# An expert FFN whose top-2 weights are multiplied into the hidden activations ahead of the down matmuls, in an eight-core audio transformer

## The chip, the cores and the metric

The kernel runs on all 8 cores of one Trainium2 chip, one program with its own part of the batch on each. A core has TensorE (PE; its weight loads, PEld, run beside its matmuls), VectorE (DVE), ScalarE (ACT), GpSimd (POOL) and the DMA queues that SyncE (SP) issues. The metric is the device time of the slowest core in microseconds.

## What is computed

64 samples of 8192 values go through a convolutional tokenizer with a small attention, then through four residual blocks: a linear attention (L0 attn), a causal attention with a top-2 expert FFN (L0 ffn), a causal ReLU attention (L1 attn) and a second expert FFN (L1 ffn). Each sample ends as 128 tokens of 64 channels. The change is in the experts of L0 ffn:

```python
h = h + _L0_attn_ref(_layernorm(h), ...)
h = h + _L0_ffn_ref(_layernorm(h), ...)
h = h + _L1_attn_ref(_layernorm(h), ...)
h = h + _L1_ffn_ref(_layernorm(h), ...)
# in _L0_ffn_ref, with x the rows after its attention (8 experts, hidden width 170, top 2):
flat = _rmsnorm(x, ln2_w).reshape(-1, Cx)
probs = jax.nn.softmax(flat @ router_w.T, axis=-1)
tp, ti = jax.lax.top_k(probs, TOPK)
tp = tp / (jnp.sum(tp, axis=-1, keepdims=True) + 1e-09)
weights = jnp.sum(tp[..., None] * jax.nn.one_hot(ti, NE, dtype=flat.dtype), axis=1)
for e in range(NE):
    hh = jax.nn.silu(flat @ w1[e].T) * (flat @ w3[e].T)
    out = out + weights[:, e:e + 1] * (hh @ w2[e].T)
```

## The kernel before

A core holds 8 samples in two streams, u1 and u0 (names end in `_1`, `_0`; the page leaves the number out), of 4 samples each (q = 0 to 3), that is 512 tokens a stream. Each stream has four PSUM banks of 128x512 floats. Both streams run the same program. u1 is ahead. What comes after what on each engine is written out by hand: each engine's stream is a Python generator, and `weave` takes turns between u0 and u1 (and a third generator of weight preparation) by a string of digits in `ORDER`. Engines wait for each other with semaphores only. `keep_warm` (L661) puts a counted number of matmuls on zeros into the PE queue (`KEEP_WARM`).

The stages of one stream are: tokenizer (to about 42 us of the trace), attention of L0 ffn, experts of L0 ffn, ReLU attention of L1 (transposes L880, projections L886 and L887, scores L894, values L902), and the second experts (L944, L959).

In the experts of L0 ffn all 8 experts are computed for all tokens. The hidden width 170 is 128 plus 42, and three experts' remainders share a tile, so there are NJ = 11 tiles of 128 rows. For tile j PE makes two banks, each with two matmuls 128x512 (the high and the low part of the weights, L847), ACT makes the silu of the first bank (L1078), and DVE multiplies it with the second bank into `hh` (L1461, 128x512; the page calls the buffer hidden). The three banks 0 to 2 are used in turn. The 8 router scores of each token come from L651; DVE ranks them and makes the 128x8 weights a sample (lines L1199 to L1236), with an exp on ACT (`exps`, L990), which stands behind the silus.

The down matmuls (`down`, L868 and L871) come when all 11 tiles are there. Here `hh` is the stationary operand, and a bank gets the 64 output channels of 8 experts side by side for the 128 tokens of one sample. DVE multiplies that bank by the weights (`weigh`, L1262, 128x512) and adds over 8 experts and the residual (`total`, L1269, from 576 to 64 values), sample by sample. Then comes the layer norm of L1 (`begin_norm`, L1166 to L1182; its inverse root on POOL, L592).

## Time and profile before

| | us |
|---|---|
| median of 3 runs | 155.0 (154.78 to 155.06) |
| the profiled execution | 154.79 |
| its span, core 0, the slowest | 153.0 |
| spans of the other cores | 150.3 to 152.1 |
| busy: PE, PEld, DVE, ACT, POOL | 139.6, 102.1, 110.9, 62.4, 55.5 |

The profiled execution's own time is 1.8 us over the span of its slowest core; the rest lies outside the first and last instruction. Matmuls of the PE are pipelined, so that a group's busy time is longer than the pitch at which its instructions follow each other; the chain of work that ended last gives the pitch. An f32 matmul appears as two instructions on PE and two weight loads; one on operands marked fp32r as one of each.

### The profile page before, as it was taken

What the parts mean: (1) busy time and instruction counts of PE and PEld (TensorE: products, weight loads), DVE (VectorE), ACT (ScalarE), POOL (GpSimd) and SP (SyncE); (2) the same over time, 40 slices, a digit from 0 to 9 for tenths busy, and PEclk for the clock granted to TensorE, in tenths of its full rate; (3) what the DMA queues carried; (4) which work ended last, traced back from release to release, by engine and by line L of the source; (5) the groups of instructions that cost most, each with busy time, mean ns of one, the idle gap of its engine ahead of it and who ended that gap; (6) DMA issues with size and microseconds to landing.
All of it is one profiled execution on the core that took longest, in us unless ns stands there. A gap on an engine that the chain in (4) does not pass through costs nothing.

```text
span 153.0 us, 2464 instructions; the slowest of 8 cores (150.3 to 153.0 us)
## 1 busy us (share of the span) xinstructions
PE 139.6 (91%) x864; PEld 102.1 (67%) x864; DVE 110.9 (72%) x306; ACT 62.4 (41%) x139; POOL 55.5 (36%) x100
## 2 busy tenths in 40 slices
PE   6998989996589879998999999999999999999990
PEld 2344436564266349845797679989779998887980
DVE  0393465888876769757548896789878797497994
ACT  3110386452014255524875574242765003737510
POOL 4451400225537394864000600015070331434772
PEclk9999999999968999869999999999999999999999
DMA  7899970000000000000000000000000000000002
GB/s 118 187 325 302 315 262 30 0 0 2 0 0 0 4 0 2 2 0 4 0 0 0 0 4 2 0 0 0 0 0 4 0 4 0 0 2 0 4 0 69
DMA packets 2364, 6.29 MB, mean 41 GB/s; under 512 B 1264, under 2 KB 1392, under 8 KB 2096
## 3 DMA queue, kind: packets, MB, share of 16 engines
q1 hardware_dynamic: 2352, 6.13, 14.2%
q8 instruction: 7, 0.11, 0.3%
q14 instruction: 5, 0.04, 0.1%
HBM read 5.87 MB, written 0.26 MB: 40 GB/s over the span
## 4 chain that ended last, share of the span: by engine, by line
PE 70%; DVE 21%; issue 3%; ACT 3%; DVEq 0%
PE PS L847 14%; PE PS L871 8%; PE PS L868 5%; PE PS L661 4%; PE PS L811 4%; PE PS L764 3%; PE PS L621 3%; DVE h1raw L1138 3%; PE PS L790 3%; PE PS L674 3%; PE PS L959 2%; PE PS L800 2%; PE PS L944 2%; PE PS L894 2%; PE PS L651 2%
## 5 line engine op out<-in xcount | busy, mean ns | idle before, releaser
L661 PE MATMUL PS<-zeros 128*128 128x512 bf16 x74 | 20.4, 381 | 0.0
L847 PE MATMUL PS<-FT,w13h 128*128 128x512 f32 x44 | 19.3, 438 | 0.0
L1461 DVE TENSOR_TENSOR hidden<-PS,gates 128x512 f32<-128x512 f32 x22 | 15.2, 689 | 4.1 <-ACT gates L1078 3.0
L1078 ACT ACTIVATE gates<-PS 128x512 f32<-128x512 f32 x22 | 13.2, 598 | 10.9 <-PE PS L847 10.8
L847 PE MATMUL PS<-FT,w13l 128*128 128x512 f32 x44 | 17.3, 394 | 0.0
L871 PEld LDWEIGHTS PS<-pack_moe,hidden 128*128 128x128 f32 x128 | 17.0, 191 | 0.0
L871 PE MATMUL PS<-pack_moe,hidden 128*128 128x64 f32 x128 | 16.9, 265 | 0.0
L1262 DVE TENSOR_TENSOR combined<-PS,WT 128x512 f32<-128x512 f32 x16 | 10.8, 688 | 2.8 <-PE PS L871 2.3
L868 PE MATMUL PS<-pack_moe,hidden 128*128 128x192 f32 (+1 forms) x48 | 12.0, 332 | 0.0
L661 PEld LDWEIGHTS PS<-zeros 128*128 128x128 bf16 x74 | 7.2, 103 | 5.6 <-issue 1.9
L847 PEld LDWEIGHTS PS<-FT,w13h 128*128 128x128 f32 x44 | 8.3, 190 | 3.4 <-issue 0.9
L539 POOL TENSOR_TENSOR rstd<-var,neg_half 128x2 f32<-128x2 f32 (+1 forms) x6 | 5.2, 872 | 14.3 <-DVE var L1182 9.8
L592 POOL TENSOR_TENSOR rstd<-var,neg_half 128x2 f32<-128x2 f32 x4 | 3.5, 874 | 18.0 <-DVE var L1182 18.0
L847 PEld LDWEIGHTS PS<-FT,w13l 128*128 128x128 f32 x44 | 8.3, 189 | 0.8
L959 PEld LDWEIGHTS PS<-pack_moe,hidden 128*128 128x128 f32 x64 | 8.4, 192 | 0.4
L959 PE MATMUL PS<-pack_moe,hidden 128*128 128x128 f32 x64 | 8.4, 274 | 0.0
L811 PEld LDWEIGHTS PS<-va,hidden 128*128 128x128 f32 x64 | 8.0, 191 | 0.2
L1421 DVE TENSOR_REDUCE nmx<-PS 128x4 f32<-128x512 f32 x8 | 5.5, 686 | 3.5 <-PE PS L790 3.5
L868 PEld LDWEIGHTS PS<-pack_moe,hidden 128*128 128x128 f32 x48 | 7.6, 192 | 0.6 <-DVE hidden L1461 0.2
L1054 ACT ACTIVATE hidden<-hidden 128x512 f32<-128x512 f32 x8 | 5.0, 628 | 7.2 <-DVE hidden L1425 7.1
L532 POOL TENSOR_TENSOR combined<-combined 128x256 f32<-128x256 f32 (+2 forms) x12 | 6.4, 530 | 3.9 <-DVE combined L1262 3.5
L811 PE MATMUL PS<-va,hidden 128*128 128x17 f32 x64 | 7.7, 253 | 0.0
(228 smaller groups left out, 309.5 us busy)
## 6 DMA issues: line engine op xcount, KB each, us to landing
pack_moe<-moe SPq DMA_DIRECT2D x1, 1952.0 KB, 18.2
pack_att<-att SPq DMA_DIRECT2D x1, 1034.5 KB, 12.5
xw<-xtaps SPq DMA_DIRECT2D x4, 192.0 KB, 4.6
pack_const<-const SPq DMA_DIRECT2D x1, 546.0 KB, 9.2
pack_moe<-moe SPq DMA_DIRECT2D x1, 512.0 KB, 18.7
pack_tok<-tok SPq DMA_DIRECT2D x1, 386.0 KB, 7.4
pack_conv<-conv SPq DMA_DIRECT2D x1, 384.0 KB, 6.2
out<-hidden SPq DMA_DIRECT2D x4, 64.0 KB, 1.7
```

The costliest lines, as they stand in the source:

```text
L532: c.mark(P.tensor_tensor(tmp[u][:, q, :, 0:n], tmp[u][:, q, :, 0:n], tmp[u][:, q, :, n:2 * n], ALU.add))
L539: P.tensor_tensor(rstd[n][u][:, r], var[n][u][:, r], neg_half[:, r], ALU.pow).then_inc(rstd_ready[u], 1)
L661: T.matmul(bank(u, n), zeros[:, 0:128], zeros[:, :], start=True, stop=True)
L811: ins = T.matmul(bank(u, 0)[:, at:at + VW], pT[s % 2][u][:, h, :], va[u][:, s, h // (NH // NKV), :], start=True, stop=True)
L847: ins = T.matmul(bank(u, k % 3), w[:, j, n, :].bitcast(F32R), FT[u][:, :, :].bitcast(F32R), start=(m == 0), stop=(m == 1))
L868: T.matmul(o[:, :, es[0]:es[-1] + 1], hh[u][:, NE + t, q * NT:(q + 1) * NT], w2r[:, t, :, 0:len(es)], start=True, stop=False)
L871: ins = T.matmul(o[:, :, e], hh[u][:, e, q * NT:(q + 1) * NT], w2[:, e, :], start=False, stop=(e == es[-1]))
L959: ins = T.matmul(by_expert(o)[:, :, 2 * j:2 * j + 2], gg[u][:, j, q * NT:(q + 1) * NT], gw2[:, j, :, :], start=False, stop=(j == NK - 1))
L1078: A.activation(sa[j % 3][u][:, :], bank(u, 2 * j % 3), ACT.Silu).then_inc(act_ready[u], 1)
L1262: V.tensor_tensor(tmp[u][:, q, :, 0:NE], o.rearrange("p (c e) -> p c e", e=NE), WT[k - 1][u][:, q, :].unsqueeze(1).broadcast_to([128, C, N ...
L1421: V.tensor_reduce(out=nmx[u][:, s, :], in_=scores, axis=AX, op=ALU.max, negate=True)\
L1461: V.tensor_tensor(hh[u][:, j, :], bank(u, (2 * j + 1) % 3), sa[j % 3][u][:, :], ALU.mult)\
```

## The change

The down matmuls of L0 ffn are turned round. The stationary operand is now the expert's 128x64 weight tile, the moving one all 512 columns of `hh` tile j. The 11 tiles of a stream add up in one PSUM bank (bank 3), in two halves: an even one goes to partitions 0 to 63, an odd one to 64 to 127. For this the top-2 weights have to be in `hh` already, with tokens along the free axis. So they are split in a high and a low part (`wsplit`), turned by 4 transposes into 16 rows of 512 tokens (`turn_weights`), copied to SBUF (`wrow`), and spread by one matmul a tile over 128 partitions (`cast`, 16 rows deep, into the next of the three banks). For tiles 0 to 4, ACT copies the bank to SBUF and POOL multiplies it in; for 5 to 10, DVE multiplies it in straight from PSUM (`scale`). The two halves are then copied by ACT (`part`), added by matmuls with a folded identity, four a stream, and added to the residual by DVE. `weigh` and `total` fall away for L0 ffn and stay for the second experts. The exp for the router moves ahead of the silus. A small pack `pick` (16 partitions) is loaded, and `moe0` gets 384 columns narrower. Casts and downs stand between the ups in one list, `STEPS`. All `ORDER` strings and `KEEP_WARM` counts (74 matmuls on zeros before, 78 now) are new, and some semaphores are merged.

```diff
-ROUTED = 3
+SCALED_BY_POOL = 5
+STEPS = ("U0 U1 U2 U3 U4 T U5 W0 U6 W5 W1 U7 W6 W2 U8 W7 D5 D0 W3 U9 W8 D6 D1 W4 U10 W9 D7 D2 W10 D8 D3 D9 D4 D10").split()
...
+DOWN = [int(step[1:]) for step in STEPS if step[0] == "D"]
...
-    "402454134010000000430",
-    "021034226340340000113",
+    "401375014634110223000",
+    "022044036210211000120",
...
-    "moe0": [("w13", NJ * 2 * 128), ("w2", NE * C), ("w2r", (NJ - NE) * RT * C)],
+    "moe0": [("w13", NJ * 2 * 128), ("w2", NE * C), ("w2r", (NJ - NE) * C)],
+    "pick": [("sel", NE + (NJ - NE) * 128)],
...
-                P.tensor_tensor(tmp[u][:, :, :, NE], H2[u][:, :, :], x2[u][:, :, :], ALU.add)\
+                P.tensor_tensor(H4[u][:, :, :], H2[u][:, :, :], x2[u][:, :, :], ALU.add)\
                     .then_inc(residual_ready[u], 1)
+
+                for i in range(SCALED_BY_POOL):
+                    yield
+                    pool.wait_ge(rows_ready[u], i + 2)
+                    pool.wait_ge(hh_ready[u], GATED["gate", i])
+                    P.tensor_tensor(hh[u][:, i, :], hh[u][:, i, :], wcast[u][i % HB], ALU.mult).then_inc(pool_done[u], 1)
...
+                route(u, 3, W["frouter"])
...
+                def up(j):
...
+                def turn_weights():
+                    yield
+                    pe.wait_ge(weights_ready[u], 1)
+                    for q in range(HB):
+                        ins = T.transpose(bank(u, 3)[0:2 * NE, q * NT:(q + 1) * NT],
+                                          wsplit[u][:, q, :, :].rearrange("p a b -> p (a b)"), W["ident"])
+                    ins.then_inc(router_mm[u], 1)
+
+                def cast(i):
+                    yield
+                    if CAST[i] == 0:
+                        pe.wait_ge(rows_ready[u], 1)
+                        pe.wait_ge(act_prep, 1)
+                    if i < NE:
+                        pick = sel[:, i:i + 1].broadcast_to([2 * NE, 128])
+                    else:
+                        pick = sel[:, NE + (i - NE) * 128:NE + (i - NE + 1) * 128]
+                    T.matmul(slot(("w", i)), pick.bitcast(F32R), wrow[u][:, :].bitcast(F32R), start=True, stop=True)\
+                        .then_inc(cast_mm[u], 1)
...
-                def down(q):
...
-                    o = by_expert(bank(u, (3, 0)[q % 2]))
-                    for t in range(NJ - NE):
...
+                def down(j):
+                    k = DOWN.index(j)
+                    if k % 2 == 0:
+                        yield
+                    if k == 0:
+                        pe.wait_ge(rows_ready[u], 1)
+                    if j < SCALED_BY_POOL:
+                        pe.wait_ge(pool_done[u], j + 1)
+                    else:
+                        pe.wait_ge(hh_ready[u], GATED["scale", j])
+                    ins = T.matmul(bank(u, 3)[64 * (k % 2):64 * (k % 2) + 64, :], w2[:, j, :] if j < NE else w2r[:, j - NE, :],
+                                   hh[u][:, j, :], start=(k < 2), stop=(k >= NJ - 2))
+                    if k == NJ - 1:
+                        ins.then_inc(down_mm[u], 1)
...
+                for p in range(PR):
+                    yield
+                    pe.wait_ge(rows_ready[u], SCALED_BY_POOL + p + 2)
+                    for n in range(2):
+                        q = 2 * p + n
+                        ins = T.matmul(bank(u, (0, 3)[p])[:, n * C:(n + 1) * C], part[u][:, q * NT:(q + 1) * NT], W["fold"],
+                                       start=True, stop=True)
...
-                yield from down(0)
-                yield from down(1)
-                yield from down(2)
...
-                yield from down(3)
...
+                yield
+                exps(u)
                 for j in range(NJ):
                     yield
                     act.wait_ge(up_mm[u], 2 * j + 1)
                     if j >= 3:
-                        act.wait_ge(hh_ready[u], j - 2)
-                    A.activation(sa[j % 3][u][:, :], bank(u, 2 * j % 3), ACT.Silu).then_inc(act_ready[u], 1)
-                yield
-                exps(u)
-
-                act.wait_ge(ublk_zeroed, 1)
+                        act.wait_ge(hh_ready[u], GATED["gate", j - 3])
+                    A.activation(sa[j % 3][u][:, :], bank(u, SLOT["a", j] % 3), ACT.Silu).then_inc(act_ready[u], 1)
+                    if j == 4:
+                        yield
+                        act.wait_ge(router_mm[u], 2)
+                        act.wait_ge(residual_ready[u], 1)
+                        A.activation(wrow[u][:, :].bitcast(F32R), bank(u, 3)[0:2 * NE, :], ACT.Copy).then_inc(rows_ready[u], 1)
+                    if 5 <= j < 5 + SCALED_BY_POOL:
+                        yield
+                        i = j - 5
+                        act.wait_ge(cast_mm[u], CAST[i] + 1)
+                        if i >= HB:
+                            act.wait_ge(pool_done[u], i - HB + 1)
+                        A.activation(wcast[u][i % HB], bank(u, SLOT["w", i] % 3), ACT.Copy).then_inc(rows_ready[u], 1)
+
+                for p in range(PR):
+                    yield
+                    act.wait_ge(down_mm[u], 1)
+                    r = slice(2 * p * NT, 2 * (p + 1) * NT)
+                    A.activation(part[u][:, r], bank(u, 3)[:, r], ACT.Copy).then_inc(rows_ready[u], 1)
...
+                c.mark(V.tensor_tensor(wsplit[u][:, :, 0, :].bitcast(F32R), picked[u][:, :, :], wide(den[3][u][:, :], NE),
+                                       ALU.mult))
+                yield
+                c.wait()
+                V.tensor_tensor(wsplit[u][:, :, 1, :], WT[0][u][:, :, :], wsplit[u][:, :, 0, :], ALU.subtract)\
...
+                def scale(i):
...
+                    V.tensor_tensor(hh[u][:, i, :], hh[u][:, i, :], bank(u, SLOT["w", i] % 3), ALU.mult)\
...
-                    weigh(u, q, 1, bank(u, (3, 0)[q % 2]))
-                    yield
-                    c.mark(total(u, q, 1, H4[u]))
-                    if q % 2 == 1:
-                        yield
-                        yield from begin_norm(u, c, 1, q // 2, H4[u])
...
+                    dve.wait_ge(down_mm[u], p + 2)
+                    dve.wait_ge(residual_ready[u], 1)
+                    c.mark(V.tensor_tensor(H4[u][:, r, :], H4[u][:, r, :],
+                                           bank(u, (0, 3)[p])[:, 0:2 * C].rearrange("p (a c) -> p a c", a=2), ALU.add))
+                    yield
+                    yield from begin_norm(u, c, 1, p, H4[u])
```

The new order shows best at three places. In all of them L880 is L847 of before, L902 a cast and L915 a down of the new kind.

On PE, in the middle of the expert stage, before: u1's old downs with u0's ups between them.

```order
L868 MATMUL PS<-pack_moe0,hidden_1 128x64x2
L871 MATMUL PS<-pack_moe0,hidden_1 128x64 x2
L847 MATMUL PS<-FT_0,w13h 128x512
L847 MATMUL PS<-FT_0,w13l 128x512
L868 MATMUL PS<-pack_moe0,hidden_1 128x64x3
L871 MATMUL PS<-pack_moe0,hidden_1 128x64 x3
```

The same place on PE in the change.

```order
L880 MATMUL PS<-FT_0,w13l 128x512
L902 MATMUL PS<-wrow_1,sel 128x512
L880 MATMUL PS<-FT_0,w13h 128x512
L880 MATMUL PS<-FT_0,w13l 128x512
L902 MATMUL PS<-wrow_0,sel 128x512
L915 MATMUL PS<-hidden_1,pack_moe0 64x512 x2
L902 MATMUL PS<-wrow_0,sel 128x512
L880 MATMUL PS<-FT_0,w13h 128x512
```

Both streams are in the same stage now, and instructions of full height (L880), of 16 rows (L902) and of 64 output partitions (L915) follow each other.

On PE, at the end of u0's downs, before: what follows them is the second experts of u1 (fhl_1, L944) and the ReLU attention of u0 alone.

```order
L871 MATMUL PS<-pack_moe0,hidden_0 128x64 x2
L646 MATMUL PS<-pack_const,fhl_1 128x128 x2
L661 MATMUL PS<-zeros 128x512
L646 MATMUL PS<-pack_const,fhl_1 128x128 x2
L661 MATMUL PS<-zeros 128x512 x3
L886 MATMUL PS<-gates_0,wqk2 128x128
L887 MATMUL PS<-wvo,gates_0 128x128
L944 MATMUL PS<-FT_1,gw1h 128x256
```

The end of u0's downs on PE in the change (L942, L948, L949, L956, L964 are L880, L886, L887, L894, L902 of before, L935 is the addition of the halves).

```order
L915 MATMUL PS<-hidden_0,pack_moe0 64x512 x5
L956 MATMUL PS<-ublk_1,gates_1 128x256
L948 MATMUL PS<-gates_1,wqk2 128x128
L949 MATMUL PS<-wvo,gates_1 128x128
L935 MATMUL PS<-pack_const,gates_0 128x64 x4
L956 MATMUL PS<-ublk_1,gates_1 128x256
L964 MATMUL PS<-gates_1 128x64 x4
L684 MATMUL PS<-zeros 128x512
L942 MATMUL PS<-pack_const,gates_0 128x128
```

u1's scores and values, which stood ahead of u0's downs before, stand behind them now, and u0's follow at once.

On DVE, the same place, before: the last sample of u0 and its norm, with u1 already at the ranking of the second router (largest_1).

```order
L1510 TENSOR_TENSOR fhl_1<-hidden_1,fhl_1 128x2x64
L1262 TENSOR_TENSOR combined_0<-PS,WT0_0 128x64x8
L1269 TENSOR_REDUCE H4_0<-combined_0 128x64
L1166 BN_STATS stats1_0<-H4_0 128x6 x2
L1171 BN_AGGR mv1_0<-stats1_0 128x2 x2
L1176 TENSOR_TENSOR gates_0<-H4_0,mv1_0 128x128
L1182 TENSOR_SCALAR var1_0<-mv1_0 128x2
L1485 SCALAR_TENSOR_TENSOR gates_0<-PS,pack_const 128x256
L1199 TENSOR_REDUCE largest_1<-PS 128x4
```

The same place on DVE in the change (L1544 gate, L1550 scale, L1572 addition to the residual, L1580 mask of the scores, L1590 end of the ReLU attention).

```order
L1544 TENSOR_TENSOR hidden_0<-PS,gates_0 128x512
L1550 TENSOR_TENSOR hidden_0<-hidden_0,PS 128x512 x2
L1580 SCALAR_TENSOR_TENSOR gates_1<-PS,pack_const 128x256
L1636 CAST b2s<-xw 32x512
L1572 TENSOR_TENSOR H4_0<-H4_0,PS 128x128
L1247 BN_STATS stats1_0<-H4_0 128x6 x2
L1252 BN_AGGR mv1_0<-stats1_0 128x2 x2
L1580 SCALAR_TENSOR_TENSOR gates_1<-PS,pack_const 128x256
L1590 SCALAR_TENSOR_TENSOR hidden_1<-PS,rstd1_1,H4_1 128x64 x2
```

`weigh` and `total` are gone, and u1's mask, its end of the ReLU attention and all behind it stand after u0's last scales.

## Rows read from the trace of the kernel before

**Rows 1.** Page, head and part 1: busy us, share of span, instructions.
```profile
span 153.0 us, 2464 instructions; the slowest of 8 cores (150.3 to 153.0 us)
PE 139.6 (91%) x864; PEld 102.1 (67%) x864; DVE 110.9 (72%) x306; ACT 62.4 (41%) x139; POOL 55.5 (36%) x100
```

**Rows 2.** Busy time by stretch: expert stage, tail, and a stretch at low clock.
```profile
core 0: us, PE busy (x) PEld busy (x) DVE busy (x) ACT busy (x) POOL busy (x), PEclk, DMA share, GB/s
75.50:127.40 51.90, 51.88 (x338) 45.12 (x338) 40.81 (x112) 22.77 (x42) 11.33 (x18) 1.00 0.00 1
127.40:153.00 25.60, 21.15 (x160) 18.66 (x158) 19.29 (x64) 11.18 (x31) 11.60 (x24) 1.00 0.05 11
...
42.40:46.90 4.50, 4.44 (x14) 3.18 (x15) 2.67 (x7) 0.38 (x1) 2.34 (x3) 0.63 0.00 0
```

**Rows 3.** Chain that ended last, in order: start, us, engine, what.
```profile
12.93 2.87 PE PS L674 x12
...
78.44 0.80 PE PS L811 x8
...
89.93 1.89 PE PS L847 x8
...
119.20 0.38 PE PS L868 x2
119.58 0.61 PE PS L871 x6
120.20 0.38 PE PS L868 x2
120.58 0.61 PE PS L871 x6
121.19 0.28 PE PS L868 x2
121.47 0.39 PE PS L871 x4
121.86 0.38 PE PS L868 x2
```

**Rows 4.** Instructions in time, PE and its loads, 24.3 to 26 us.
```profile
25.12 0.66 PE L712 MATMUL PS<-hidden 128*64 128x128 f32 x8
...
24.36 0.52 PEld L695 LDWEIGHTS PS<-hidden 32*128 32x128 f32 x8 [0.17 <-issue]
...
25.71 0.33 PEld L661 LDWEIGHTS PS<-zeros 128*128 128x128 bf16 x3 [0.17 <-issue]
```

**Rows 5.** Groups by line and shape, 75.5 to 127.4 us.
```profile
line engine op names shapes xcount | busy us, mean ns | idle before us <-releasers
L871 PEld LDWEIGHTS PS<-pack_moe,hidden 128*128 128x128 f32 x128 | 17.0, 191 | 0.0
L1461 DVE TENSOR_TENSOR hidden<-PS,gates 128x512 f32<-128x512 f32 x22 | 15.2, 689 | 4.1 <-ACT gates L1078 3.0 <-PE PS L847 0.7
L1078 ACT ACTIVATE gates<-PS 128x512 f32<-128x512 f32 x22 | 13.2, 598 | 10.9 <-PE PS L847 10.8
...
L990 ACT ACT_TABLE_LOAD x2 | 2.6, 1283 | 0.0
```

**Rows 6.** Instructions in time on DVE, at three places.
```profile
116.20 0.47 DVE L1495 SCALAR_TENSOR_TENSOR hidden<-PS,rstd,H 128x64 f32<-128x64 f32 x2
...
128.13 0.75 DVE L1269 TENSOR_REDUCE H<-combined 128x64 f32<-128x576 f32 x1
...
133.42 0.47 DVE L1495 SCALAR_TENSOR_TENSOR hidden<-PS,rstd,H 128x64 f32<-128x64 f32 x2
...
138.67 0.29 DVE L1510 TENSOR_TENSOR fhl<-hidden,fhl 128x128 f32<-128x128 f32 x1
```

**Rows 7.** Waits of DVE in the tail: total us, times, longest.
```profile
DVE largest L1199 <- PE PS L651: 1.8, 2, 0.9
DVE gates L1485 <- PE PS L894: 1.3, 2, 0.8
```

**Rows 8.** Groups by line and shape, whole trace.
```profile
L512 POOL TENSOR_TENSOR w13l<-pack_moe,w13h 128x512 fp32r<-128x512 f32 x5 | 6.3, 1268 | 0.3
```

More of the change, by code:

```diff
@@ L49 @@
 POOLED = 2
-ROUTED = 3
+SCALED_BY_POOL = 5
+STEPS = ("U0 U1 U2 U3 U4 T U5 W0 U6 W5 W1 U7 W6 W2 U8 W7 D5 D0 W3 U9 W8 D6 D1 W4 U10 W9 D7 D2 W10 D8 D3 D9 D4 D10").split()
+SLOTS = [(kind, int(n)) for step in STEPS if step[0] in "UW" for kind, n in
+         ((("a", step[1:]), ("b", step[1:])) if step[0] == "U" else (("w", step[1:]),))]
+SLOT = {what: n for n, what in enumerate(SLOTS)}
+CAST = {n: k for k, n in enumerate(n for kind, n in SLOTS if kind == "w")}
+DOWN = [int(step[1:]) for step in STEPS if step[0] == "D"]
+GATED = [(kind, n) for j in range(NJ) for kind, n in (("gate", j), ("scale", j - 1)) if kind == "gate" or n >= SCALED_BY_POOL]
+GATED = {what: n + 1 for n, what in enumerate(GATED + [("scale", NJ - 1)])}
 BLOCK = 32
@@ L313, in build @@
         tmp = [t[:, :].rearrange("p (b c e) -> p b c e", b=HB, c=C) for t in combined]
+        wcast = [[t[:, b * TOK:(b + 1) * TOK] for b in range(HB)] for t in combined]
+        sel = sb("sel", [2 * NE, NE + (NJ - NE) * 128])
+        wsplit = sbs("wsplit", [128, HB, 2, NE])
+        wrow = sbs("wrow", [2 * NE, TOK])
+        part = at(gates, 4, 2, "p t -> p t")
         H4 = sbs("H4", [128, HB, C])
@@ L434, in _ @@
                 sp.dma_start(xs[r:r + TAPS * 2 * B, at:at + HALF // 4], xtaps[n]).then_inc(x_in[n], 16)
-            for name in ("conv2", "tok", "const", "att", "moe0", "moe1"):
+            for name in ("conv2", "tok", "const", "att", "pick", "moe0", "moe1"):
                 load(name)
@@ L831, in stream, with slot @@
                 yield
-                for j in range(NJ):
+                pe.wait_ge(FT_ready[u], 1)
+                route(u, 3, W["frouter"])
+                def slot(what):
+                    k = SLOT[what]
+                    if k >= 3:
+                        kind, n = SLOTS[k - 3]
+                        if kind == "a":
+                            pe.wait_ge(act_ready[u], n + 1)
+                        elif kind == "b":
+                            pe.wait_ge(hh_ready[u], GATED["gate", n])
+                        elif n < SCALED_BY_POOL:
+                            pe.wait_ge(rows_ready[u], n + 2)
+                        else:
+                            pe.wait_ge(hh_ready[u], GATED["scale", n])
+                    return bank(u, k % 3)
+                def up(j):
                     yield
-                    if j == 0:
-                        pe.wait_ge(FT_ready[u], 1)
                     if j % W13_TILES == 0:
@@ new lines, in stream @@
+                for step in STEPS:
+                    if step[0] == "U":
+                        yield from up(int(step[1:]))
+                    elif step[0] == "W":
+                        yield from cast(int(step[1:]))
+                    elif step[0] == "D":
+                        yield from down(int(step[1:]))
+                    else:
+                        yield from turn_weights()
+                for p in range(PR):
[5 more added lines that the diff above has]
+                                       start=True, stop=True)
```

180 lines of the change are left out of this document (90 added, 90 removed).

## The prediction

> **What bounds the kernel now.** I read the page's first part first: PE is busy 91% of the span, DVE 72%, ACT and POOL about 40% [rows 1]. A share says little about a kernel with several stages, so the second view is the busy time by stretch [rows 2]. The experts of L0 ffn, from the first up (75.5 us) to the last old down (127.4 us), take 51.9 us, and PE is busy in all of it, at full clock. The tail from there takes 25.6 us; PE is busy 21.2 and DVE 19.3 of it. The third view is the chain that ended last [rows 3]. In the expert stage it is made of PE work alone, so there it is the pitch of PE's instructions that counts. One old down (a sample) is the six rows from 119.20 to the next one's start at 121.86, so 2.66 us, and 8 of them cost 21.3 us. In the tail it goes back and forth between PE, ACT and DVE, and ends in DVE and the stores, 2.0 us behind DVE's last instruction.
>
> So I add up three pieces: what comes before the first up, the expert stage by PE's work, and the tail by DVE's.
>
> **Before the first up: +1.3 us.** In the kernel before, u1's ups begin while u0 is still in its attention. One of the pieces left over is the group of value matmuls at 78.44, 0.80 us [rows 3]. Two of these, one group of transposes, and u0's last turn and projection now stand ahead of the first up: 1.6 and some 1.2, so 2.8 us of PE. Against that, u0's queries are turned before u1's second scores now, so u0 runs closer behind u1, and I take back about half. The bounds: +2.8 if PE is full there, and -1.7 if the low clock between 42.4 and 46.9 (0.63 of full in the mean, so 4.5 x 0.37 lost [rows 2]) does not come back with the new places of the matmuls on zeros. The first up is then at 76.8 us. The loads of `pick` and the narrower `moe0` I cost at nothing: the DMA is quiet long before 75 us.
>
> **The expert stage: 51.9 becomes 49.7, so -2.2 us.** Removed are the 8 old downs. PE's work in the new stage, up to u0's last down, is:
> - 88 up matmuls at the pitch of 1.89/8 = 0.236 us [rows 3]: 20.8.
> - 22 casts, of the same length and type: 5.2.
> - 22 new downs of 512 columns in f32, in pairs on the two column halves, and a lone one a stream: 12 steps. The nearest row is the six 512-column matmuls in f32 that run as pairs on two row halves: 2.87 us for 3 steps, with the entry [rows 3]. Less 0.2 for the entry, that is 0.89 a step: 10.7.
> - transposes, a router, the first half of the additions and u1's first projections: some 34 small instructions at 0.61/6 = 0.10 [rows 3]: 3.5.
> Together that is 40.2 us. That column halves run side by side can be read from L712, whose output has 64 partitions: eight instructions in 0.66 us, where two of 128 columns at full width took 0.28 (so eight would take 1.1) [rows 3, 4].
>
> What the count of columns leaves out is the change of shape. Where PE goes from full height to 32 rows, and from 64 output partitions back to full width, its loader stands idle for 0.17 us each time, with no semaphore to wait for [rows 4]. In the new order casts (16 rows), new downs (64 output partitions) and turned weights stand between the ups. I counted 41 such changes in the order up to u0's last down: 41 x 0.17 = 7.0 us, so 47.2. The Trainium skill (TensorEngine Tiling (Array Packing), Key Properties) says that a change of tiling mode drains TensorE. The trace agrees, and its 0.17 us is what I use; a reader of the gain from packing alone would leave the 7.0 us out and come to 151.9 us.
>
> To this I add waits. Before, the stage holds few, since old downs fill them: silu waits show up on ACT and DVE, not on PE [rows 5]. The new stage has u1 alone for its first five banks, with three banks and a silu of 0.6 and a gate of 0.69 behind each pair [rows 5]. The exps now stand among the silus, and u0's costs two table loads of 1.28 [rows 5] in the ACT queue ahead of silus for which the ups wait. I take 2.5 us. So 49.7, and the last down ends at 126.5.
>
> DVE loses 8 weighings and 8 totals (0.69 and 0.75) and gains 12 scalings of 0.69 [rows 5, 6], four small additions and four small instructions for the split weights; it was busy 40.8 of 51.9 us and has room. ACT gains ten copies of 0.6, two for `wrow` and four for `part`, 9 us on 22.8. POOL gains ten multiplications of 128x512, at 1.27 each [rows 8]: 12.7 us on 11.3. All hide beside PE; if POOL's cover went, the new downs of tiles 0 to 4 would wait, which is in the slow rival below.
>
> **The tail: 25.6 becomes 30.6, so +5.0 us.** Before, the streams are half a stage apart. u1's ReLU attention ran beside u0's ups, and its end and split on DVE run from 116.20 on beside u0's old downs [rows 6]. In the new order all of this stands behind u0's last scaling. The same 24 instructions for u0 are those between 133.42 and 138.67 that are not the router's [rows 6]; their durations add up to 4.6 us. To them come two masks (0.84), the norm of u0's first pair (1.0) and a cast (0.66): 7.1. The last weighing and total go (1.4), and two additions of 0.3 come: 19.3 + 6.3 = 25.6 us of DVE in the tail, and 2.0 behind it. Before, DVE stood idle for 25.6 - 19.3 - 2.0 = 4.3 us there, 3.1 of them for two results of PE each [rows 7]. With two streams at the same point some of this is filled and some comes back, since both wait for the same kind of result. Bounds: +2.0 if all idle time is filled, +6.3 if none. I take 3.0 left, so 30.6.
>
> **The sum.** 154.8 + 1.3 - 2.2 + 5.0 = 158.9 us, made against the profiled execution (154.79; its span of 153.0 and 1.8 around it). The median is 0.2 higher, which changes nothing here.
>
> **The rivals.**
> Drains cost nothing. PE often waits for a bank, a silu or POOL in this stage anyway, and a drain beside such a wait is free. For it: DVE, ACT and POOL all have more to do, so waits will be there. Against it: the waits stand at ups, and half of the changes of shape are in the rows of casts and downs at the end of the stage, where the inputs are ready. It decides if PE's waits without drains are over 7.0 us in all; then the drains sit in them, and with waits of 2.5 beside the work it is 158.9 - 7.0 = 151.9 us, faster than before. 17%.
> A full tail. If the second stream fills nearly all idle time of DVE, the tail is 27.6 and the time 155.9. For it: both streams have independent work; against it: ranking, norm and split are chains in which each instruction waits for the last. 12%.
> Chains set the expert stage. A cast needs ranking, split, transposes and a copy; a tile takes three banks in turn instead of two; POOL's 1.27 us a tile comes behind an ACT copy. If waits are 6.5 instead of 2.5, it is 162.9. 13%.
> The halves don't run side by side. Then ten steps of two take twice as long, 10 x 0.86 = 8.6 us, so 167.5. L712 speaks against it [rows 4]. 5%. The Trainium skill (TensorE: Matmul & The Clock Gate, What overlaps and what doesn't) says that weight loads overlap running matmuls only in another row group, and both halves here use all rows. By that rule the four loads of a step would lie bare, which would come out near this rival. The loads of L712 do not follow it, so it gets no chance of its own.
>
> **How the numbers follow.** The forecast as worked out, 156.5 to 161.5, has 53%. A measurement of this kernel can tell about 0.2% (0.3 us) from no change. Faster by more are the first rival, a small part of the second and the case in which the low clock goes away: 24%. Within 0.2%: 5%. Slower: 71%. The range of 151.0 to 163.0 us leaves out the last rival, the upper part of the third and a part of the first, about 15 to 20%.
>
> **What would show it.** In the profile of the changed kernel: the first up near 76.8 us; the loader idle by issue at casts and new downs, about 7 us over 41 places; a step of two new downs at 0.86 to 0.89 us in the chain; the last new down near 126.5; DVE busy about 25.6 us in the tail and the tail near 30.6. The forecast is wrong if the loader's idle time at changes of shape is small or lies beside semaphore waits, if the stage is under 45 us, or if the tail stays near 26.

## The result and the profile after

The changed kernel takes 164.8 us (164.4 to 165.4, four runs) against 154.9, a ratio of 1.065, interval 1.061 to 1.068. The direction was as forecast; the time is 5.9 us above the forecast and outside its range. The profiled execution took 164.42; the span of its slowest core, core 7, is 162.6, so the same 1.8 us lie outside it. Some executions of a kernel are slower, with one die at a lower clock; the ratios, and the times in the table of new orders, are of the others. The head of the page and part 1, beside [rows 1]:

```profile
span 162.6 us, 2358 instructions; the slowest of 8 cores (159.3 to 162.6 us)
PE 145.9 (90%) x782; PEld 90.9 (56%) x782; DVE 110.1 (68%) x310; ACT 69.0 (42%) x155; POOL 67.3 (41%) x110
```

Again the shares say little. The busy time by stretch does, beside [rows 2]: the expert stage, the tail, and a stretch at the lower clock that this core did not have before.

```profile
core 7: us, PE busy (x) PEld busy (x) DVE busy (x) ACT busy (x) POOL busy (x), PEclk, DMA share, GB/s
82.40:131.10 48.70, 47.26 (x191) 25.25 (x190) 32.76 (x82) 25.26 (x47) 19.46 (x22) 1.00 0.00 1
131.10:162.60 31.50, 25.62 (x184) 22.09 (x184) 24.00 (x95) 12.80 (x36) 15.20 (x31) 0.97 0.04 9
...
54.80:58.20 3.40, 3.40 (x12) 1.84 (x11) 0.72 (x2) 1.39 (x3) 3.40 (x4) 0.50 0.01 2
```

| us | before | forecast | measured |
|---|---|---|---|
| first up at | 75.5 | 76.8 | 82.4 |
| expert stage | 51.9 | 49.7 | 48.7 |
| tail | 25.6 | 30.6 | 31.5 |
| outside the span | 1.8 | 1.8 | 1.8 |

Stage and tail are each within 1 us of the sum, and the same within 0.1 us on all eight cores. **The whole miss stands ahead of the first up: +6.9 us, where the sum had +1.3.**

The chain that ended last, from the middle of the expert stage (start, us, what), is PE work alone, as in [rows 3]:

```profile
106.36 0.42 PE PS L902
106.78 0.66 PE PS L880 x2
107.44 0.42 PE PS L902
107.86 1.01 PE PS L915 x4
...
112.64 1.87 PE PS L915 x8
...
119.29 3.58 PE PS L915 x14
```

A lone cast and the two ups behind it take 1.08 us, where three matmuls at 0.236 would take 0.71: 0.37 for going down to 16 rows and back. Downs grow by 0.86 us for four instructions (two tiles, one on each column half): 1.01 for four, 1.87 for eight, and 3.58 for the 14 instructions of seven tiles. PE's loader in this stage (busy us and mean ns, then its idle time and what ended it) shows the changes of shape as idle time that no semaphore ends, as `<-issue` in [rows 4]:

```profile
L880 PEld LDWEIGHTS PS<-FT,w13h 128*128 128x128 f32 x44 | 8.3, 188 | 6.5 <-issue 3.2 <-ACT gates L1143 2.0 <-DVE hidden L1544 0.2
L902 PEld LDWEIGHTS PS<-wrow,sel 16*128 16x128 f32 x22 | 3.6, 181 | 7.7 <-issue 7.2 <-ACT combined L1155 0.4
L915 PEld LDWEIGHTS PS<-hidden,pack_moe 128*64 128x64 f32 x44 | 2.9, 136 | 4.9 <-issue 4.5 <-DVE hidden L1550 0.3
```

By issue the loader stands idle for 3.2 + 7.2 + 4.5 = 14.9 us in these rows. That is not yet what the changes of shape cost, since a loader can be idle beside a matmul that runs.

What stands ahead of the first up is best read on cores whose clock fell only once, near 42 us. The cores of one execution don't reach a place at the same time, so the time is taken from a matmul that all have, the first turn of `combined` (L639, L662 in the change). Before, core 1 has its clock fall once; PE's instructions in time (group's busy time, wait before it):

```profile
42.77 0.44 PE L639 MATMUL PS<-pack_const,combined 128*128 128x128 f32 x2 [2.22 <-DVE combined L1394]
...
72.82 0.66 PE L646 MATMUL PS<-pack_const,fhl 128*128 128x128 f32 x4 [0.37 <-DVE fhl L1451]
73.32 0.60 PE L800 MATMUL PS<-pack_const,hidden 128*128 128x128 f32 x4
73.75 0.96 PE L811 MATMUL PS<-va,hidden 128*128 128x17 f32 x8
74.56 0.48 PE L847 MATMUL PS<-FT,w13h 128*128 128x512 f32 x1
```

After, that is core 2 (L823, L834, L846, L674 are L800, L811, L823, L651 of before):

```profile
41.88 0.69 PE L662 MATMUL PS<-pack_const,combined 128*128 128x128 f32 x2 [3.30 <-DVE combined L1480]
...
72.36 0.63 PE L823 MATMUL PS<-pack_const,hidden 128*128 128x128 f32 x4
72.82 1.92 PE L834 MATMUL PS<-va,hidden 128*128 128x17 f32 x16
...
76.83 0.66 PE L669 MATMUL PS<-pack_const,fhl 128*128 128x128 f32 x4 [0.63 <-DVE fhl L1537]
...
77.54 0.61 PE L846 MATMUL PS<-pack_att,gates 128*128 128x128 f32 x4
...
78.20 1.03 PE L674 MATMUL PS<-pack_att,FT 128*128 128x8 f32 x8
79.09 0.48 PE L880 MATMUL PS<-FT,w13h 128*128 128x512 f32 x1
```

From that turn to the first up it is 31.8 us before and 37.2 now: +5.4 with the same clock. Other such cores give the same, 31.8 on five cores before, 37.1 to 37.3 on five now. Over the whole stretch ahead of the first up, the trace has 64 value instructions, not 48; 32 transposes of scores, not 28; 8 output projections, not 4; 12 turns of rows (L662), not 10; and 8 router instructions, which before stood behind the first ups. At their pitches that is 1.6 + 0.5 + 0.4 + 0.3 + 0.9 = 3.7 us of PE. There are four more matmuls on zeros as well, 0.9 us at 0.22 each; the rows for this stretch, before and now:

```profile
L661 PE MATMUL PS<-zeros 128*128 128x512 bf16 x23 | 6.5, 384 | 0.0
...
L684 PE MATMUL PS<-zeros 128*128 128x512 bf16 x27 | 9.0, 431 | 0.0
```

PE is idle for 3.3 us of the stretch instead of 2.4, 0.6 of it ahead of L669. With 3.7, 0.9 and 0.8 the 5.4 is accounted for.

The rest lies on the slowest cores, core 0 before and core 7 now:

```profile
42.46 0.44 PE L639 MATMUL PS<-pack_const,combined 128*128 128x128 f32 x2 [2.22 <-DVE combined L1394]
...
43.17 0.44 PE L662 MATMUL PS<-pack_const,combined 128*128 128x128 f32 x2 [3.30 <-DVE combined L1480]
```

Core 7 is 0.7 us later already at this turn. Both have a second stretch at 1.2 GHz ahead of the first up, core 0 at 64 us before, core 7 at 54.8 us now, and need 33.1 and 39.2 us to the first up. So the second stretch costs 1.3 us before and 2.0 now, net 0.7. In the change cores 0 and 4 have such further stretches too (at 53 to 55 us, core 4 at 77 as well), and their first ups are at 81.8 and 81.9. **The 6.9 us are 5.4 of order at the same clock, 0.7 of clock, and 0.7 from ahead of 42 us.**

One more thing stands there. POOL now splits two weight tiles (L526, L529) at 75.8 to 79.8 us, and DVE's instructions beside it are stretched. DVE in time:

```profile
75.91 0.81 DVE L1531 TENSOR_TENSOR gates<-gates,rms 128x256 f32<-128x256 f32 x1 [1.13 <-POOL rms L599]
76.75 1.24 DVE L1534 CAST fhl<-gates 128x256 fp32r<-128x256 f32 x1
...
78.74 1.35 DVE L1537 TENSOR_TENSOR fhl<-gates,fhl 128x256 f32<-128x256 f32 x1
```

On the same core the three took 0.42, 0.29 and 0.43 us before, at 70.5 to 71.7 us, with no POOL instruction beside them. Of this stretching, what PE waits for is at most the 0.6 us ahead of L669.

### The profile page after: what moved, and what is told of

It is laid out like the page before. It is cut to its first block, busy times and chain, and to the rows that moved or that the text cites. A ratio compares the mean times of both kernels' runs of the same rounds, so it can differ in the third digit from the quotient of the medians.

```text
span 162.6 us, 2358 instructions; the slowest of 8 cores (159.3 to 162.6 us)
## 1 busy us (share of the span) xinstructions
PE 145.9 (90%) x782; PEld 90.9 (56%) x782; DVE 110.1 (68%) x310; ACT 69.0 (42%) x155; POOL 67.3 (41%) x110
## 4 chain that ended last, share of the span: by engine, by line
PE 70%; DVE 19%; ACT 7%; issue 3%; DVEq 0%; ACTq 0%
PE PS L880 13%; PE PS L915 7%; PE PS L902 5%; PE PS L684 5%; PE PS L834 4%; PE PS L1017 3%; PE PS L787 3%; PE PS L644 3%; PE PS L823 3%; DVE h1raw L1219 3%; PE PS L813 3%; PE PS L697 2%; PE PS L956 2%; DVE hidden L1363 2%; PE PS L669 1%
## 5 line engine op out<-in xcount | busy, mean ns | idle before, releaser
L609 POOL TENSOR_TENSOR hidden<-hidden,combined 128x512 f32<-128x512 f32 x10 | 12.6, 1274 | 25.2 <-ACT combined L1155 25.2
L684 PE MATMUL PS<-zeros 128*128 128x512 bf16 x78 | 22.6, 398 | 0.0
L1544 DVE TENSOR_TENSOR hidden<-PS,gates 128x512 f32<-128x512 f32 x22 | 14.8, 686 | 8.7 <-ACT gates L1143 5.9
L880 PE MATMUL PS<-FT,w13h 128*128 128x512 f32 x44 | 19.1, 435 | 1.4 <-ACT gates L1143 1.4
L880 PE MATMUL PS<-FT,w13l 128*128 128x512 f32 x44 | 17.3, 394 | 0.0
L1143 ACT ACTIVATE gates<-PS 128x512 f32<-128x512 f32 x22 | 12.3, 594 | 3.4 <-PE PS L880 3.3
L880 PEld LDWEIGHTS PS<-FT,w13h 128*128 128x128 f32 x44 | 8.3, 188 | 6.5 <-issue 3.2
L915 PE MATMUL PS<-hidden,pack_moe 128*64 128x512 f32 x44 | 11.6, 606 | 0.0
L684 PEld LDWEIGHTS PS<-zeros 128*128 128x128 bf16 x78 | 7.8, 106 | 6.1 <-issue 2.0
L902 PE MATMUL PS<-wrow,sel 16*128 16x512 f32 x22 | 9.6, 470 | 0.0
L1155 ACT ACTIVATE combined<-PS 128x512 f32<-128x512 f32 x10 | 5.8, 596 | 7.5 <-PE PS L902 7.5
L880 PEld LDWEIGHTS PS<-FT,w13l 128*128 128x128 f32 x44 | 8.3, 189 | 1.0
L1017 PEld LDWEIGHTS PS<-pack_moe,hidden 128*128 128x128 f32 x64 | 8.5, 192 | 0.3
L834 PEld LDWEIGHTS PS<-va,hidden 128*128 128x128 f32 x64 | 7.9, 191 | 0.2
L902 PEld LDWEIGHTS PS<-wrow,sel 16*128 16x128 f32 x22 | 3.6, 181 | 7.7 <-issue 7.2
L1550 DVE TENSOR_TENSOR hidden<-hidden,PS 128x512 f32<-128x512 f32 x12 | 7.8, 680 | 0.1
L834 PE MATMUL PS<-va,hidden 128*128 128x17 f32 x64 | 7.7, 256 | 0.0
```

The lines of the kernel that those rows point to most:

```text
L609: P.tensor_tensor(hh[u][:, i, :], hh[u][:, i, :], wcast[u][i % HB], ALU.mult).then_inc(pool_done[u], 1)
L684: T.matmul(bank(u, n), zeros[:, 0:128], zeros[:, :], start=True, stop=True)
L834: ins = T.matmul(bank(u, 0)[:, at:at + VW], pT[s % 2][u][:, h, :], va[u][:, s, h // (NH // NKV), :], start=True, stop=True)
L880: ins = T.matmul(o, w[:, j, n, :].bitcast(F32R), FT[u][:, :, :].bitcast(F32R), start=(m == 0), stop=(m == 1))
L902: T.matmul(slot(("w", i)), pick.bitcast(F32R), wrow[u][:, :].bitcast(F32R), start=True, stop=True)\
L915: ins = T.matmul(bank(u, 3)[64 * (k % 2):64 * (k % 2) + 64, :], w2[:, j, :] if j < NE else w2r[:, j - NE, :], hh[u][:, j, :], start=(k < 2 ...
```

## Experiments

The theories at the start: (A) the changes of shape cost the stage some 4 to 8 us; (B) the miss ahead of the first up comes from the new order, by its PE work and the clock; (C) it comes from POOL's splits beside DVE; (D) the new experts' start costs time whatever the order. Each run was timed beside the kernel before, which took 154.8 us each time.

**Casts at full height.** The 16 rows of `sel` and `wrow` are padded with zeros to 128. What is computed is the same, and no cast changes the shape.

```diff
-        sel = sb("sel", [2 * NE, NE + (NJ - NE) * 128])
+        sel = sb("sel", [128, NE + (NJ - NE) * 128])
-        wrow = sbs("wrow", [2 * NE, TOK])
+        wrow = sbs("wrow", [128, TOK])
-                        pick = sel[:, i:i + 1].broadcast_to([2 * NE, 128])
+                        pick = sel[:, i:i + 1].broadcast_to([128, 128])
```

> The changed kernel with its 22 casts at full height: the pick and the turned weights stand in tiles of 128 rows whose rows from 16 on are zero, so a cast no longer changes the shape of TensorE's work. Nothing else moves; the result is the same. Theory A (the changes of shape are on the path): in the trace of the change a cast that stands alone between ups has a pitch of 0.42 us where an up matmul has 0.24, and the two ups behind it 0.66 where two otherwise take 0.47, so about 0.37 us per place where casts stand between ups; some 16 such places: the expert stage is 4 to 6 us shorter (48.7 to about 43.5) and the time falls from 164.8 to about 160. Theory B (the idle time lies beside waits, drains cost nothing): under 1 us. The first up stays at 82.4 us in both.

Measured: 160.4 us (ratio 1.033, 1.025 to 1.042), 4.5 below the changed kernel. The stage is 44.7 us instead of 48.7 on every core, the tail the same 31.5. The chain:

```profile
103.19 0.92 PE PS L882 x4
104.10 0.23 PE PS L904
104.34 0.46 PE PS L882 x2
```

A cast and two ups are 0.69 us now: the 0.37 is gone, and it was on the path. A is shown for the casts. The loader's idle time by issue in the three rows falls from 14.9 us to 7.2, for 4.0 us of time: about half of it had been hidden.

**Downs at full width too.** As the run before, with each down 128 columns wide into all 128 partitions (the upper half isn't used), one after the other.

```diff
-                    ins = T.matmul(bank(u, 3)[64 * (k % 2):64 * (k % 2) + 64, :], w2[:, j, :] if j < NE else w2r[:, j - NE, :],
-                                   hh[u][:, j, :], start=(k < 2), stop=(k >= NJ - 2))
+                    ins = T.matmul(bank(u, 3), packs["moe0"][:, j * C:j * C + 128], hh[u][:, j, :],
+                                   start=(k == 0), stop=(k == NJ - 1))
```

> As e1_tall_casts, and the new downs at full width as well: the stationary operand is 128 columns wide (the expert's 64 and the 64 behind them in the pack, whose results fall into partitions 64 to 127 and are multiplied by zeros in the addition), all eleven tiles add up in the same place, with no column halves. No change of shape is left in downs. Theory A: two downs one behind the other cost 2 x 0.43 = 0.86 us, what a step of two halves cost, so the downs themselves cost the same; 7 groups of downs lose 0.2 to 0.35 us each: 1.5 to 2.5 us less than e1_tall_casts, some 158. Theory B: no difference to e1_tall_casts (under 0.5 us). If the halves had given a real gain by running side by side, this run is slower than e1_tall_casts by up to 5 us.

Measured: 167.2 us (1.081, 1.076 to 1.087), its stage 51.2 against 44.7. Neither theory gave this, and it is more than the 5 us named last. I had taken 0.43 us for a down, but that is one of its two f32 instructions. The chain has the reason:

```profile
110.13 3.43 PE PS L917 x8
...
118.28 6.01 PE PS L917 x14
```

Eight instructions take 3.43 us where halves take 1.87. Two tiles on two halves take the 0.86 us of one tile at full width, so the halves do run side by side. That is 22 against 12 steps, so 8.6 us more, where the stage grew by 6.5. The 2.1 between them I put down to the changes of shape at the downs; it is a remainder, and no run shows it by itself.

**POOL's splits earlier.** Two of its weight steps moved ahead of the attention's end.

```diff
-    "gpsimd": "222222222111010011100222020112222100001102212021010111111001000100110100111111000100000",
+    "gpsimd": "222222222111010011100222020222211100001102212021010111111001000100110100111111000100000",
```

> The changed kernel with one change of order on GpSimd: the two splits of the up weights (four instructions, 75.8 to 79.8 us in the change) stand ahead of u1's two instructions of its RMS norm, not behind them, so they run in GpSimd's idle time from 64.2 us on. Theory A (GpSimd slows VectorE): the three SBUF to SBUF instructions of u1's norm and split on VectorE, 0.82, 1.24 and 1.35 us in the change against 0.42, 0.30 and 0.43 before, go back to those values. Since u0's value matmuls hold TensorE until 77.9 us, the first up comes 0.8 to 1.2 us earlier and the time falls by about 1 us, to 164. If the slow VectorE alone set the first up, it would be 2.3 us. Rival (the slow instructions have another cause): they stay slow, and the time stays at 164.8.

Measured: 167.3 us (1.080, 1.073 to 1.087), slower still. The stretching went away for the cast (L1534 back at 0.29 us) and L1537 (0.41), though not for L1531 (0.95), and PE no longer waits ahead of L669. But it came back at the splits' new place: on core 2 two instructions of L1500 took 2.12 us instead of 0.61, and PE ran 1 us late from there. On top of that, TensorE was at 1.2 GHz for 3 to 8 us between 75 and 86 us on every core. So the run doesn't price C by itself. It shows that POOL's splits beside DVE cost PE about 1 us at one place; at the other they can cost at most the 0.6 us of L669, and that is no cause of the whole 5.4.

**The old experts in the new order.** The code of before, its engines in the changed kernel's order, with its matmuls on zeros, up to the end of u1's attention and u0's values.

```diff
 KEEP_WARM = (
-    "402454134010000000430",
-    "021034226340340000113",
+    "401375014630000000430",
+    "022044036210210000113",
```

> The kernel before, with the order of the change and its counts of matmuls on zeros up to the end of u1's attention and u0's value matmuls on all engines (the splits of the up weights on GpSimd included); from there on its own order. No expert code is changed. Theory A (the order of the attention, not the new expert code, is what moved the first up): the first up comes at 81 to 83 us instead of 75.5. Behind it some 2.4 us of u0's value and transpose groups are already done and don't stand between the ups, so the time is 155 + 6.5 - 2.4 = about 159. Rival (the new code moved it, by its loads, its semaphores or its exps): the first up stays at 75.5 to 77 and the time at 155.

Measured: 165.7 us (1.071, 1.065 to 1.076). The first up is at 81.5 to 85.0, with 10.2 to 13.7 us at 1.2 GHz from 77 to 82 us on; the tail is the old 25.7. I had expected about 159. So old code in this order is as late as the new, and B is shown as far as it says that an order alone can do it. The run doesn't part PE work from clock, since no core of it kept its clock, and the lateness is not the same sum: on core 0 PE stands idle for 2.7 us waiting for u1's rows and FT, where the changed kernel has the projection, the router and matmuls on zeros.

**Three matmuls on zeros moved.** From behind the wait at 52.4 us to ahead of it, in the changed kernel.

```diff
-    "401375014634110223000",
+    "401375017334110223000",
```

> The changed kernel with three of its 78 matmuls on zeros moved: from behind to ahead of TensorE's wait for the first exp of u1's attention (2.2 us of idle TensorE ending at 54.6 us; six of them run behind it from 55.8 us). In the change, four of the eight cores of the profiled execution show 1.2 GHz from 53 to 57 us or from 77 to 80 us, and their first up is 2 to 3 us later than on the others. Theory C (the idle stretch ahead of it brings the clock down): the stretch at 1.2 GHz near 54 us is gone on all cores, the slowest core is like the best (159.3 us of span), and the time falls to 161 to 162. Theory D (the clock there doesn't depend on these): 164 to 165, with the same stretch on some cores.

Measured: 163.6 us (1.057, 1.055 to 1.059), 1.3 better, where the theories gave 161 to 162 or 164 to 165. The low stretch at 54 us is gone on every core. In its place six cores fall to 1.2 GHz at 73 to 76 us, and reach the first up at 80.1 to 81.7; the other two at 78.5 and 78.7.

**New orders for old and new code.** Whole orders for all engines, laid out afresh from the durations in the traces, first with regard to these alone, then twice with regard to the clock as well: for the old code, the changed code and the code with tall casts (which has its downs in three groups instead of four).

```diff
-STEPS = ("... W2 U8 W7 D5 D0 W3 U9 W8 D6 D1 W4 U10 W9 D7 D2 W10 D8 D3 D9 D4 D10").split()
+STEPS = ("... W2 U8 W7 W3 U9 W8 D5 D0 D6 D1 W4 U10 W9 W10 D7 D2 D8 D3 D9 D4 D10").split()
...
-    "401375014634110223000",
-    "022044036210211000120",
+    "70330f120052040031010",
+    "20001e022100053000110",
```

> e1_tall_casts (the change with casts at full height) with a new order on all engines, new counts of matmuls on zeros and the new downs in three groups per stream instead of six. The order was laid out from the durations of the instructions in the trace of the change: u1's attention goes first again, so that u1's ups start while u0 is in its attention. Theory A (the new expert code is cheaper than the old one, and its order costs what it gained): the first up comes at 74 to 76 us, the expert stage no longer holds the streams at the same point, and the time falls under that of the kernel before: 147 to 152 us. Theory B (the new code itself is what costs): it stays above 155. Clock: each further stretch at 1.2 GHz costs the slowest core 1 to 3 us, as the cores of the change show (first up 79.1 on cores with one such stretch before it, 81.8 to 82.4 on those with more).

> The changed kernel, no instruction of its experts altered (casts of 16 rows, column halves, its list of steps), with only its order on the engines and its counts of matmuls on zeros new, laid out in the same manner as in e5_new_order. Theory A (the order is what made the change slow): first up at 75 to 76 us instead of 79 to 82, the last new down at about 120 to 122, and a time of 151 to 156 us, about that of the kernel before. Theory B (the order isn't it): above 160. The difference to e5_new_order is the price of the changes of shape of the casts: 4 to 6 us.

> The kernel before, with old experts untouched, and an order and counts of matmuls on zeros laid out in the same manner as in e5_new_order and e6_after_new_order. It is the yardstick for these two: if it falls as far as they do, then a part of their gain is the order's and not the new experts'. Expected: the first up at 72 to 74 us, the end of the old downs at 122 to 125, and 149 to 154 us where the clock stays high. If the order of the kernel before was as good as it gets, it is 155 or above.

> e5_new_order showed 1.2 GHz for 3.4 to 13.7 us between 69 and 83 us on its eight cores, where u0's transposes and value matmuls (17 columns each) stand in a row, and its first up at 79.8 to 85.0 us where the durations alone gave 75. This kernel has the same code as e5_new_order (tall casts, three groups of downs), with another order and 39 matmuls on zeros instead of 79, laid out so that no stretch of the attention holds only waits and small matmuls, and so that GpSimd's SBUF instructions don't meet VectorE's. Theory A (order and clock hide what the new expert code gains): the first up at 74 to 76 us on all cores, hardly any 1.2 GHz behind 50 us, and 146 to 151 us, below the kernel before. Theory B (the new code costs more than the old in any order): above 155.

> The code of e9_casts_order2 (tall casts, three groups of downs) with a third order. In e9 the first up came at 75.0 us on the cores that never fell to 1.2 GHz and at 76.2 to 77.5 on the others, the expert stage took 45.7 us and the tail 32.3, against 25.6 in the kernel before, since both streams are in it together. This order starts from that of the kernel before, in which the streams are half a stage apart. Theory A (the new expert code is worth having, the order gave its gain away): the first up at 73 to 76, the tail at 26 to 29 us, and 149 to 154 us, below the 154.8 of the kernel before. Theory B (in any order the new code is no cheaper): 155 or more.

| | tall casts | changed code | old code |
|---|---|---|---|
| first layout | 162.8 | 172.2 | 161.3 |
| second | 157.8 | 163.4 | 164.3 |
| third | 160.0 | | 164.4 |

The best (157.8) has a ratio of 1.020, 1.013 to 1.028. Each came out above what its theory A gave; for the changed code in the second layout that was 151 to 155, for the old code in the second and third 149 to 153 and 152 to 157. No layout beats the kernel before, the old code in the new layouts least of all, so its own order was the best one tried. Two layouts of one code differ by up to 8.8 us. That is as much as codes differ in one layout, so a row of the table doesn't compare codes.

On the two cores of the second layout that kept their full clock up to the tail, the tall casts have a span of 153.0. Two cores of the kernel before did so as well, and theirs are shorter:

```profile
core 2: 153.1 us, clock 1.000
...
core 5: 153.0 us, clock 1.000
...
core 4: 150.3 us, clock 0.993
...
core 6: 150.7 us, clock 0.999
```

So with the clock held the new experts, in the best order tried, are still 2.3 to 2.8 us behind: the stage is 45.7 us instead of 51.9, but the tail is 32.3 instead of 25.6. The start can be had for less than 5.4 us, though:

```profile
74.96 0.49 PE L883 MATMUL PS<-FT,w13h 128*128 128x512 f32 x1
```

This is core 5. The turn of `combined` is at 41.8 there, so it takes 33.2 us to the first up, where such cores took 30.3 before and 36.0 in the order of the change with tall casts: +2.9 instead of +5.7. The same values, transposes, projections, turns and router instructions stand ahead in it, but 13 matmuls on zeros instead of 27.

**The attention's order kept.** The last pair: all engines in the order of before for what they start up to 74 us, its matmuls on zeros too, and the new experts behind it, with tall casts and with the changed kernel's (16 rows).

```diff
 KEEP_WARM = (
-    "401375014634110223000",
-    "022044036210211000120",
+    "402454134012110001000",
+    "021034226340320020111",
```

> The code of the kernel with tall casts, but all five engines keep the instruction order of the kernel before, its matmuls on zeros too, for what they start up to 74 us of its span; behind that stand the new experts in an order laid out from durations. If the order of the attention part alone made the first up later, the first up stands near 75 us again (74.4 to 75.5), the expert stage at 44.5 to 46 and the tail at 31.5 to 32.5: 75 + 45 + 32 and 1.8 outside the span are 154, beside 154.8 before (no difference, within 1.5). The rival is that the new experts' own start (the selection and the first casts, which had to be put somewhere near the first up) costs time whatever the order of the attention, or that the clock of TensorE falls once more behind 74 us: then the first up stands at 77 or later, and the time is 157 or more.

> The same with the code of the changed kernel (casts at 17 rows). If the order of the attention part is what cost 7 us, the first up is near 75 us and the stage 48 to 49.5, the tail 31.5 to 32.5: 75 + 49 + 32 + 1.8 = 158, which is the forecast on record (158.9) within a microsecond, 6 to 7 below the changed kernel and 4 us above the kernel with tall casts of the same run. The rival is a time of 161 or more with the first up at 78 or later.

Measured: 162.5 us (1.052, 1.046 to 1.057) and 166.5 us (1.078, 1.069 to 1.086). Neither came in as expected; the tall casts are 4.0 ahead again. The cores of the second:

```profile
core 0: 158.6 us, clock 0.989
core 1: 164.3 us, clock 0.929
core 2: 160.9 us, clock 0.949
core 3: 158.4 us, clock 0.989
```

Core 3, whose clock fell once, had the first up at 79.0, not at 75. From its turn of `combined` (41.8) that is 37.2 us, the same as in the changed kernel. PE's order was that of before only up to the value matmuls at 70 us. Next but for two matmuls on zeros would have been u1's turn (L646 before, at 72.82 on core 1); here it stands behind the rest of u0's transposes and values. PE on that core:

```profile
73.93 1.92 PE L835 MATMUL PS<-va,hidden 128*128 128x17 f32 x16
75.69 0.59 PE L685 MATMUL PS<-zeros 128*128 128x512 bf16 x2
76.12 0.60 PE L670 MATMUL PS<-pack_const,fhl 128*128 128x128 f32 x4
...
78.11 1.00 PE L675 MATMUL PS<-pack_att,FT 128*128 128x8 f32 x8
78.97 0.48 PE L881 MATMUL PS<-FT,w13h 128*128 128x512 f32 x1
```

It is again the end of u0's attention and the router that stand ahead: the turn of u1's rows starts at 76.12, 3 us after DVE had them. So the +5.4 does not come from the attention's order up to 70 us. It comes with letting u0 end its attention before u1 starts its experts, which goes with two streams at the same point. Core 1 then shows the clock's part with the same instructions, at 1.2 GHz from 72.7 us on:

```profile
72.88 1.73 PE L835 MATMUL PS<-va,hidden 128*128 128x17 f32 x8
74.44 1.09 PE L824 MATMUL PS<-pack_const,hidden 128*128 128x128 f32 x4
75.33 3.44 PE L835 MATMUL PS<-va,hidden 128*128 128x17 f32 x16
```

1.92 becomes 3.44 us, and the first up is at 84.0. Of theory D this much is true, that the new experts start later in every order tried, by 5.4 us in the changed kernel and 2.9 at best; but 3.7 of it is the same PE work moved, not new work.

## Why the prediction was wrong

**"Before the first up: +1.3 us" failed.** It measured +6.9, and is 5.6 us over its term; stage (-1.0) and tail (+0.9) nearly cancel, so the sum is 5.5 too low. It failed in four places:
- I counted 2.8 us of PE for u0's values, transposes, last turn and projection. The trace gives the same 2.8, but the 8 router instructions, 0.9 us, now stand ahead as well, and I had not moved them.
- I left the four more matmuls on zeros out: 0.9 us.
- "I take back about half", since u0 runs closer behind u1, did not come true in this order: nothing was taken back, and 0.8 us of waits came on top.
- The clock was given one bound, a gain of 1.7. It was a net loss of 0.7, and 0.7 more came from ahead of 42 us, where the cores of one execution lie up to 1.3 us apart; the sum has no term for that. The 2.8 that I called the bound "if PE is full there" held no loss of clock at all.

**The expert stage, forecast 49.7, measured 48.7.** The step of two downs was forecast at 0.89 and is 0.86. Forty-one changes of shape at 0.17 were to be 7.0 us. Those at the casts alone are worth 4.0 (48.7 to 44.7 with tall casts), and the remainder that I put down to the downs, up to the last, is 2.1: 6.1 together. That the price was near is in part luck: I took the loader's idle time for the cost, "about 7 us over 41 places", and it was 14.9 us by issue, about half of it hidden in the part that the tall casts removed. The Trainium skill (TensorEngine Tiling (Array Packing), Key Properties) says that a change of tiling mode drains TensorE; the trace agrees, at 0.37 us for going and coming back. The loader's three rows show waits of 2.9 us for ACT and DVE, where I took 2.5.

**The tail, forecast 30.6, measured 31.5.** DVE was to be busy 25.6 us in it and is 24.0; it stands idle 7.5 instead of 3.0 + 2.0, since two streams at the same point wait for the same kind of PE result (mask L1580 waits 4.4 us for PE, in four waits). Why DVE had 1.6 us less to do than I counted stays open. The tail lay between 30.7 and 33.7 in every run with the new experts: at least 5 us that each of them pays.

**The rivals.** Drains at no cost: ruled out by the tall casts. A full tail (27.6): no run came near it. Waits of 6.5 in the stage (162.9): nearer to the time than the forecast, but for a wrong reason, as the stage was short. Halves that don't run side by side: ruled out by the run with downs at full width. The Trainium skill (TensorE: Matmul & The Clock Gate, What overlaps and what doesn't) would have weight loads overlap running matmuls only in another row group. Here they use all rows, and four instructions still take 0.86 us; the measurement decides, the loads are hidden.

**What stays open.** Why one core keeps its clock and another with the same instructions loses it. In the last run cores 1 and 3 had PE idle for the same 0.39 and 0.7 us ahead of 72.7 us; one fell and the other did not. And whether the first up of u1 could stand ahead of u0's last values in the new scheme, as before: all orders with the new experts had u0's attention end first. The first layout was meant to start u1's ups earlier, but all values stand ahead of the first up in its trace as well, so this was not tried.

## What to carry to other kernels

When two streams run staggered, a rewrite that brings them to the same point must be priced where they meet: list everything of the second stream that now stands ahead of the first one's next stage, router, turns and matmuls on zeros included, and take none of it back unless a wait in the trace has room for it. A new hand-written order is a change of its own with a price of its own, up to 9 us between two layouts of one code here; test it with the old code first. Compare cores by the time from an instruction that all have, and cores with the same clock with each other. If a matmul of few rows stands between full-height ones on the path, try padding it with zeros to full height: 22 casts gave 4 us that way.

## What the hardware showed unexpectedly

- The stretches at 1.2 GHz differ from core to core in one execution, and the slowest core sets the time: in the last run 158.4 us without an added one, 164.3 with 17 us of it. With one taken away (zeros moved ahead of the wait at 52.4 us) others appeared 20 us later on six cores.
- What PE did before a fall doesn't tell it alone: on core 7 of the changed kernel PE was busy 1.89 us from 50.75 to 54.80 and the clock fell; on core 2 it ran the same instructions from 49.11 to 53.16, busy 1.89 us as well, and the clock stayed at 2.4 GHz.
- DVE's cast from SBUF to SBUF, 0.29 us by itself, took 1.24 beside a POOL subtraction (L529); a subtraction on DVE went from 0.43 to 1.35. The Trainium skill (SBUF — State Buffer, SBUF: two separate sides) describes a port pair that DVE and GpSimd lock against each other for a whole instruction. The trace agrees, by a single instruction that took 0.95 us longer while POOL's of 1.32 us ran.
